# Graph attention and a mixture of experts: shared passes for two norms' variances, a shorter scale block, and a reordered ramp

### What is the reference?

```python
x = x + gnn(layernorm(x), adj, W, a)
x = x + ffn(layernorm(x), Wg, bg, W1, W3, W2)

def gnn(h, adj, W, a):
    Wh = h @ W
    e = leaky_relu(Wh @ a[:256] + swapaxes(Wh @ a[256:], 1, 2), 0.2)
    attention = softmax(where(adj > 0.5, e, -9e15), axis=1)
    return elu(einsum('bst,bto->bso', attention, Wh))

def ffn(x, Wg, bg, W1, W3, W2):
    top_vals, top_idx = top_k(x @ Wg + bg, 2)
    gate = scatter(softmax(top_vals), top_idx)
    return sum over experts e: gate[:, e] * ((silu(x @ W1[e]) * (x @ W3[e])) @ W2[e])
```

### Which lines change?

The two norms' statistics go into one tile, and one pass of five operations makes both variances; the sum of means goes to GpSimd, which multiplies it by -0.5. The power of two that `x` is scaled by no longer sits in the second norm's variance: it is applied where the rows are split into halves. The scale block keeps three operations; the sum over two matrices is made once for all experts. Expert 0 is loaded, measured, scaled and split one step earlier. In the preamble the identity comes ahead of the tables, ScalarE loads the exponential's table at the start, the first turn of `x` comes ahead of the score columns, and VectorE takes the first statistics ahead of them. The running token number becomes a table.

```diff
+        def scaled_here(k):
+            return k == 0 or (k % 2 == 1 and k > 1)
 # SyncE, step(q, k)
-                if k % 2 == 1 and here.exists(NG):
+                if scaled_here(k) and here.exists(NG):
                     spread_wmax(here.pair)
                 if Group(q, k + 1).exists(NG):
                     load_adj(Group(q, k + 1))
-                if k % 2 == 0 and here.exists(NG):
+                if k == -1:
+                    load_weights(0)
+                if k % 2 == 0 and k > 0 and here.exists(NG):
                     after(sp, wlo_ready, 3 * here.pair)
                     load_weights(here.pair)
 # GpSimd: the affine_selects of ident, eye64 and lower now ahead of the iotas
...
 # GpSimd, rstds(front, back)
-                    pool.wait_ge(var1_ready, front.number + 1)
-                if back.exists(NG):
-                    pool.wait_ge(var2_ready, back.number + 1)
                 if front.exists(NG) or back.exists(NG):
+                    pool.wait_ge(var_ready, front.number + 1)
                     v.tensor_tensor(rs[par][:, cols], ve[par][:, cols], half[:, cols], ALU.pow)\
                         .then_inc(rstd_ready, 1)
                 if back.exists(NG):
+                    v.tensor_tensor(nms[back.slot2][:], msum[back.slot2][:], half[:, 0:G], ALU.mult).then_inc(nms_ready, 1)
+                    pool.wait_ge(nms_ready, back.number + 1)
                     pool.wait_ge(rstd_ready, back.number + 4)
-                    v.tensor_tensor(nmr2[back.slot2][:], nm2[back.slot2][:], rs2[back.slot2], ALU.mult)\
+                    v.tensor_tensor(nmr2[back.slot2][:], nms[back.slot2][:], rs2[back.slot2], ALU.mult)\
                         .then_inc(nmr2_ready, 1)
 # ScalarE
             act.wait_ge(dve_set, 14)
+            v.activation(scale_probe[:], ones8[:, 0:1], ACT.Exp)
...
-                if k % 2 == 1 and here.exists(NG):
+                if scaled_here(k) and here.exists(NG):
                     split_weights(here.pair, 0)
...
-                v.activation(xhi[s][:, :, 0:n * P], tokens(ps_xt[:], KD, n), ACT.Copy).then_inc(xhi_ready, 1)
+                v.activation(xhi[s][:, :, 0:n * P], tokens(ps_xt[:], KD, n), ACT.Copy, scale=XS).then_inc(xhi_ready, 1)
 # VectorE
             def norm_variances(front, back):
...
+                w = slice(0 if front.exists(NG) else 1, 2 if back.exists(NG) else 1)
...
+                if back.exists(NG):
+                    c2.settle()
+                    c2.tick(v.tensor_tensor(msum[back.slot2][:], stats[:, 1, :, 1], stats[:, 1, :, 4], ALU.add))
+                    c2.end()
+                gap, left, sq, rest = (spread[:, i, w, :] for i in range(4))
+                cv.tick(v.tensor_tensor(gap, stats[:, w, :, 1], stats[:, w, :, 4], ALU.subtract))
+                cv.tick(v.tensor_tensor(left, stats[:, w, :, 2], stats[:, w, :, 5], ALU.add))
+                cv.settle()
+                cv.tick(v.scalar_tensor_tensor(out=sq, in0=gap, scalar=0.25, in1=gap, op0=ALU.mult, op1=ALU.mult))
+                cv.tick(v.tensor_scalar(rest, left, 1.0 / D, EPS, ALU.mult, ALU.add))
+                cv.settle()
+                if back.exists(NG):
+                    c2.settle()
+                after(dve, rstd_ready, front.number - 1)
+                v.tensor_tensor(ve[front.slot2][:].rearrange("p (a j) -> p a j", a=2)[:, w, :], sq, rest, ALU.add)\
+                    .then_inc(var_ready, 1)
 # weights_scale, after the reduction
-                cw.link(v.tensor_scalar(wmaxc[:], wmaxa[:], 1e-30, None, ALU.max))
-                cw.link(v.tensor_scalar(ebits[:], wmaxc[:].bitcast(I32), 0x7F800000, None, ALU.bitwise_and))
-                cw.link(v.tensor_copy(ebf[:], ebits[:]))
-                cw.link(v.tensor_tensor(hbf[:], ebf[:, 0:1], ebf[:, 1:2], ALU.add))
+                cw.link(v.tensor_scalar(ebits[:], wmaxa[:].bitcast(I32), 0x7F800000, None, ALU.bitwise_and))
+                cw.link(v.tensor_scalar(ebf[:], ebits[:], 27.0 * 2 ** 23, None, ALU.max))
                 v.tensor_scalar(sbits[:, bass.ds(it, 1), :].rearrange("p a b -> p (a b)"), ebf[:], -1.0,
                                 268.0 * 2 ** 23, ALU.mult, ALU.add).then_inc(wscale_ready, 1)
-                cw.link(v.tensor_scalar(hbf2[:], hbf[:], -1.0, 378.0 * 2 ** 23, ALU.mult, ALU.add))
-                v.tensor_scalar(hbits[:, bass.ds(it, 1)], hbf2[:], 200.0 * 2 ** 23, 2.0 ** 23, ALU.min, ALU.max)\
-                    .then_inc(hbits_ready, 1)
 # step(q, k)
-                if not odd and Group(q, k - 2).exists(NG):
-                    weights_low(Group(q, k - 2).pair, 2)
+                if k == 1:
+                    weights_low(0, 2)
+                ready = Group(q, k - 2)
+                if not odd and ready.exists(NG) and not (ready.known and ready.number == 0):
+                    weights_low(ready.pair, 2)
...
-                if odd and here.exists(NG):
+                if scaled_here(k) and here.exists(NG):
                     weights_scale(here.pair)
...
                 norm_variances(after_next, back)
+                if k == -2:
+                    score_columns()
+                if k == -1:
+                    weights_max(0)
                 if front.exists(NG):
                     diagonal(front)
...
-                if odd and here.exists(NG):
+                if scaled_here(k) and here.exists(NG):
                     weights_low(here.pair, 0)
                     weights_low(here.pair, 1)
-                if not odd and here.exists(NG):
+                if not odd and k > 0 and here.exists(NG):
                     weights_max(here.pair)
...
 # x_low, in the second stage
-                v.tensor_tensor(xlo[s][:, :, 0:n * P], tokens(ps_xt[:], KD, n), xhi[s][:, :, 0:n * P],
-                                ALU.subtract).then_inc(xlo_ready, 1)
+                v.scalar_tensor_tensor(out=xlo[s][:, :, 0:n * P], in0=tokens(ps_xt[:], KD, n), scalar=XS,
+                                       in1=xhi[s][:, :, 0:n * P], op0=ALU.mult, op1=ALU.subtract).then_inc(xlo_ready, 1)
 # TensorE: the four matmuls of the score columns now behind the first turn
+            turn_x(Group(0, 0), 0)
+            pe.wait_ge(wT_copied, KD)
...
```

More of the change, by code:

```diff
@@ L142, in gat_moe_kernel @@
         rev = sb("rev", [P, 2 * G, NE])
-        tok = sb("tok", [P, 2 * G])
+        tok = sb("tok", [P, NPAIR, 2 * G])
         tio = sb("tio", [P, NT + 1])
@@ L168, in gat_moe_kernel @@
         ebf = sb("ebf", [P, 3])
-        hbf = sb("hbf", [P, 1])
-        hbf2 = sb("hbf2", [P, 1])
-        wmaxc = sb("wmaxc", [P, 3])
+        hsum = sb("hsum", [P, NE])
         hbits = sb("hbits", [P, NE], I32)
@@ L175, in gat_moe_kernel @@
         adjs = [sb(f"adjs{i}", [S, 2 * G, S]) for i in range(2)]
[L176 to L180, removed]
+        stats = sb("stats", [P, 2, G, 6])
+        spread = sb("spread", [P, 4, 2, G])
+        msum = [sb(f"msum{i}", [P, G]) for i in range(2)]
+        nms = [sb(f"nms{i}", [P, G]) for i in range(2)]
         ve = [sb(f"ve{i}", [P, 2 * G]) for i in range(2)]
         rs = [sb(f"rs{i}", [P, 2 * G]) for i in range(2)]
-        ve1, rs1 = ([b[i][:, 0:G] for i in range(2)] for b in (ve, rs))
-        ve2, rs2 = ([b[1 - i][:, G:2 * G] for i in range(2)] for b in (ve, rs))
+        rs1 = [rs[i][:, 0:G] for i in range(2)]
+        rs2 = [rs[1 - i][:, G:2 * G] for i in range(2)]
         nmr2 = [sb(f"nmr2{i}", [P, G]) for i in range(2)]
@@ L304, in gat_moe_kernel @@
         chaint = sem("chaint")
-        var1_ready = sem("var1_ready")
+        var_ready = sem("var_ready")
+        nms_ready = sem("nms_ready")
+        chainv = sem("chainv")
         rstd_ready = sem("rstd_ready")
@@ L322, in gat_moe_kernel @@
         x1_ready = sem("x1_ready")
-        var2_ready = sem("var2_ready")
         nmr2_ready = sem("nmr2_ready")
@@ L337, in gat_moe_kernel @@
         picked = sem("picked")
-        hbits_ready = sem("hbits_ready")
         scattered = sems("scattered", 4)
@@ L528, in _ @@
             put(v.memset(lower[:], 1.0))
+            pool.wait_ge(pool_set, 3)
+            v.affine_select(out=ident[:], in_=ident[:], compare_op=ALU.not_equal, fill=1.0, base=0,
+                            pattern=[[-1, P]], channel_multiplier=1).then_inc(consts_ready, 1)
+            v.affine_select(out=eye64[:], in_=eye64[:], compare_op=ALU.not_equal, fill=1.0, base=0,
+                            pattern=[[-1, S]], channel_multiplier=1).then_inc(consts_ready, 1)
+            pool.wait_ge(consts_ready, 2)
+            v.affine_select(out=eye64[:], in_=eye64[:], compare_op=ALU.not_equal, fill=1.0, base=-S,
+                            pattern=[[-1, S]], channel_multiplier=1).then_inc(consts_ready, 1)
+            v.affine_select(out=lower[:], in_=lower[:], compare_op=ALU.is_gt, fill=0.0, base=0,
+                            pattern=[[1, P]], channel_multiplier=-1).then_inc(consts_ready, 1)
+            put(v.memset(half[:], -0.5))
+            put(v.memset(padrow[:], 0.0))
```

(69 more changed lines are left out.)

### What did one profiled run look like?

One profiled execution on the slowest core, in us unless ns is written; L12 is line 12 of the kernel. 1 busy time (PEld: TensorE's weight loads), 2 busy tenths in 40 slices (PEclk: granted clock), 3 DMA queues, 4 the chain that ended last, 5 costly groups with the idle time before them and its releaser, 6 DMA issues.

```text
span 921.2 us, 23308 instructions
## 1 busy us (share of the span) xinstructions
PE 804.1 (87%) x6536; PEld 693.4 (75%) x6537; DVE 619.3 (67%) x1813; ACT 372.0 (40%) x743; POOL 501.3 (54%) x489
## 2 busy tenths in 40 slices
PE   6797877877875349999999999999999999899993
PEld 4565755665654249898999989989889989789982
DVE  3589998899898856665666556556665565576652
ACT  1466555565564223333343333333333333234330
POOL 4032486676687774554554545555555455465554
PEclk9979997988895569999999999999999999999997
DMA  5152563565554562332332323323323233143211
GB/s 183 15 165 67 161 238 126 175 200 164 180 174 124 191 196 88 97 98 82 107 96 87 102 69 94 98 76 90 93 84 92 72 100 100 53 117 108 74 64 57
DMA packets 76842, 104.99 MB, mean 114 GB/s; under 512 B 20206, under 2 KB 59246, under 8 KB 76786
## 3 DMA queue, kind: packets, MB, share of 16 engines
q1 hardware_dynamic: 56434, 52.63, 20.6%
q0 software_dynamic: 19776, 50.63, 16.0%
q10 hardware_dynamic: 576, 1.07, 0.3%
HBM read 61.50 MB, written 46.45 MB: 117 GB/s over the span
## 4 chain that ended last, share of the span: by engine, by line
DMA 30%; PE 29%; DVE 17%; issue 14%; POOL 5%; POOLq 2%; SPq 1%; ACT 1%; DVEq 1%; ACTq 0%
DMA xs<-out_dram,yidx 11%; PE bank L1454 6%; PE bank L1456 6%; PE bank L1455 6%; DMA out_dram<-xs,yidx 5%; DMA wst<-in_L_ffn_W_dram 5%; DMA wtops<-wtop 3%; DVE wmax L1035 3%; PE bank L1481 3%; PE bank L1482 3%; PE bank L1483 3%; DVE wall L1056 3%; DMA wtop<-wmax 2%; POOL out_dram L648 2%; DVE xs L1242 2%
## 5 line engine op out<-in xcount | busy, mean ns | idle before, releaser
L1454 PE MATMUL bank<-rows,wall 128*128 128x256 f16 (+1 forms) x1136 | 298.9, 268 | 4.4 <-DVE xs L1226 4.4
L1455 PE MATMUL bank<-rows,wall 128*128 128x256 f16 (+1 forms) x1136 | 298.8, 268 | 0.0
L1456 PE MATMUL bank<-rows,wall 128*128 128x256 f16 (+1 forms) x1136 | 298.8, 268 | 0.0
L648 POOL DMA_INDIRECT out_dram<-xs,yidx x128 | 130.0, 1016 | 154.3 <-DVE xs L1242 130.7
L784 ACT ACTIVATE exh<-xs 128x512 f16<-128x512 f32 (+1 forms) x142 | 86.4, 609 | 293.2 <-DVE xs L1226 289.0
L639 POOL DMA_INDIRECT xs<-out_dram,yidx x128 | 138.0, 1078 | 76.6 <-DMA out_dram<-xs,yidx 38.6
L586 POOL DMA_INDIRECT disp<-rows,idx x128 | 134.5, 1051 | 47.8 <-issue 46.0
L1242 DVE SCALAR_TENSOR_TENSOR xs<-bank,gate,xs 128x256 f32<-128x256 f32 (+1 forms) x142 | 66.1, 469 | 125.2 <-DMA xs<-out_dram,yidx 104.5
L1481 PE MATMUL bank<-wall,exh 128*128 x540 | 147.3, 273 | 0.7
L1482 PE MATMUL bank<-wall,exh 128*128 x540 | 147.3, 273 | 0.0
L1483 PE MATMUL bank<-wall,uu 128*128 x540 | 147.2, 273 | 0.0
(11 more groups left out here) (207 smaller groups left out, 1212.2 us busy)
## 6 DMA issues: line engine op xcount, KB each, us to landing
wst<-in_L_ffn_W_dram SPq DMA_DIRECT2D x24, 512.0 KB
x1s<-disp SPq DMA_DIRECT2D x36, 260.0 KB
xs<-in_x_dram SPq DMA_DIRECT2D x16, 512.0 KB, 5.0
out_dram<-x1s SPq DMA_DIRECT2D x16, 512.0 KB, 5.1
whs<-disp SPq DMA_DIRECT2D x28, 260.0 KB, 2.9
adjs<-in_adj_dram SPq DMA_DIRECT2D x16, 128.0 KB, 4.2
disp<-rows,idx POOLq DMA_INDIRECT x128
xs<-out_dram,yidx POOLq DMA_INDIRECT x128, 2.8
```

The costliest lines, as they stand in the source:

```text
L648: v.indirect_dma_start(out_rows, bass.IndirectOffsetOnAxis(ap=tokens_of(t)[:, j:j + 1], axis=0), yr[t % 2][:, j, :], None, bounds_check=T - 1,
L1454: v.matmul(dst, hi, xh[:, k, :], start=(k == 0), stop=False)
L1455: v.matmul(dst, hi, xl[:, k, :], start=False, stop=False)
L1456: last = v.matmul(dst, lo, xh[:, k, :], start=False, stop=(k == KD - 1))
```

### What were the times without the change?

| | |
|---|---|
| time, median of 3 runs | 929.25 us (928.74 to 929.32) |
| the profiled execution's own time | 922.97 us |
| its span | 921.2 us |
| busy: PE, PEld | 804.1 us (87%), 693.4 us (75%) |
| busy: DVE, ACT, POOL | 619.3 us (67%), 372.0 us (40%), 501.3 us (54%) |

### Did it help?

Change in run time: -1.3%.

The changed kernel takes 916.17 us (median of 4 runs, 914.16 to 916.6) beside 929.29 us before: a ratio of 0.9868, 95% interval 0.9835 to 0.9901, so 13.1 us faster with bounds of 9.2 and 15.3. The traced executions are nearer to each other: spans of 921.2 us before and 912.4 after. The traced execution of before was quicker (922.97 us) than its timed ones (928.7 to 930.5), so the traces can place 8.8 us of the 13.1.

What follows compares the result with a forecast made beforehand. VectorE's order was taken to bound the attention stage, whose end moves the kernel's end. Savings of 3 + 7.5 + 8.4 = 18.9 us were taken as 17, giving 912.5 us, range 905 to 921.

Steps and rivals of the forecast that it cites:

- the ramp: Preamble and first three steps, before the later pairs: reordering and handling the first expert earlier save 10.5 us.
- steps 0 to 2: First three steps of the attention stage: first expert's maximum, scale and splits move a step earlier, saving 7.5 us.
- this limit: In steps 1 and 2, once shortened, TensorE and ScalarE may limit; so 17 us was taken, not 18.9.
- The early weights: Start of kernel: 1.5 MB of weights might hold back first x tiles and first projection; 20 us there gives 931.
- the saving in each later pair of groups: Seven later pairs: scale block saves 0.9 us, variance block 0.3 us, 1.2 a pair, 8.4 us in all.

Runs made afterwards that it cites:

- ramp and scale block: Kernel before plus reordered preamble, earlier first expert and shorter scale block; variances in separate passes and running token number kept: 911.91 us beside 920.12, ratio 0.9906.

### Why was the prediction right on the ramp and wrong on the loop?

Predicted were 912.5 us (905 to 921) and a gain of 17 us. Measured were 916.17 us and 13.1 us, and 6.0 us when both kernels were timed again on another chip (914.13 beside 920.12). **The main cause of the gain is the ramp**: with the preamble's order and the earlier first expert alone, the kernel took 910.31 us beside 921.36; with the shared variance pass, the shorter scale block and the token table (the small operations) alone, 922.01 us. The preamble and the first expert were not run apart. That 916.17 us came so near to 912.5 is in part luck. With nothing for the shorter blocks in the loop, the prediction's own sum gives 918.75 us, also inside its range, and against the second measurement its 17 us are nearly three times too many.

**The ramp (3 us forecast for the preamble, 7.5 for steps 0 to 2 with the first expert's weights handled earlier) was sized right in sum.** The lead at the second expert's scale block is 10.2 us. It splits otherwise than forecast. Up to the first diagonal 5.86 us were won (25.32 to 19.46 us), not 3. The first two pairs of projections in the chain of waits before

```profile
15.63 3.81 PE bank L1359 x8
...
20.97 3.81 PE bank L1359 x8
```

and after

```profile
12.00 3.80 PE bank L1357 x8
...
16.91 2.01 PE bank L1357 x8
```

The first starts 3.63 us earlier, and the second then took 2.01 us for 3.81. The granted clock reads 1.00 in both kernels there, and one of the three kernels with the preamble of before had the 2.01 us too, so that part does not come from the new order alone. Steps 0 to 2 gave 4.35 us, not 7.5: in step 2 the scores now wait 3.06 us for TensorE. The prediction named this limit, and took less than 2 us off for it.

**The early weights delayed nothing.** The way to a slower kernel that was named, the 1.5 MB ahead of the third x tile, did not happen: the first statistics, the first maximum (13.93 us) and the third tile's statistics (21.40 us) ran without idle time ahead of them. (The 931 us named for 20 us of such delay would be 932.5 by the prediction's own 912.5.)

**The step that failed is the saving in each later pair of groups.** It took what VectorE saves there, 0.9 us in the scale block and 0.3 us in the variances, off the kernel's time, seven times: 8.4 us. With the small operations alone the kernel took 922.01 us beside 921.36, a ratio of 0.9998 (0.9975 to 1.002). It went wrong in three places.

First, the shared pass saves no time on VectorE. The timeline of VectorE before, from the start of the last two statistics to the diagonal:

```profile
79.94 0.75 DVE L890 BATCH_NORM_STATS2 st<-x1s 128x6 f32<-128x256 f32 x2
80.61 0.15 DVE L862 TENSOR_TENSOR sm<-st 128x4 f32<-128x4 f32 x1
80.68 0.16 DVE L863 TENSOR_TENSOR sm<-st 128x4 f32<-128x4 f32 x1
80.75 0.16 DVE L861 TENSOR_TENSOR sm<-st 128x4 f32<-128x4 f32 x1
...
81.34 0.28 DVE L873 TENSOR_TENSOR ve<-sm 128x4 f32<-128x4 f32 x2
81.53 0.43 DVE L896 TENSOR_TENSOR diag<-eye,whs 128x256 f32<-128x256 f32 x1
```

and of the changed kernel:

```profile
69.08 0.75 DVE L869 BATCH_NORM_STATS2 stats<-x1s 128x6 f32<-128x256 f32 x2
69.94 0.17 DVE L934 TENSOR_TENSOR msum<-stats 128x4 f32<-128x4 f32 x1
70.02 0.17 DVE L937 TENSOR_TENSOR spread<-stats 128x8 f32<-128x8 f32 x1
70.10 0.17 DVE L938 TENSOR_TENSOR spread<-stats 128x8 f32<-128x8 f32 x1
70.30 0.17 DVE L940 SCALAR_TENSOR_TENSOR spread<-spread 128x8 f32<-128x8 f32 x1
70.39 0.17 DVE L941 TENSOR_SCALAR spread<-spread 128x8 f32<-128x8 f32 x1
70.59 0.17 DVE L946 TENSOR_TENSOR ve<-spread 128x8 f32<-128x8 f32 x1
70.67 0.42 DVE L875 TENSOR_TENSOR diag<-eye,whs 128x256 f32<-128x256 f32 x1
```

Both stretches last 1.59 us, with twelve operations and with six; over the 14 steps that do both norms they last 1.56 to 1.83 us before and 1.59 to 2.18 after. Independent operations start 0.07 to 0.09 us apart. One that waits for the result just written starts 0.20 us after it (70.10 to 70.30, 70.39 to 70.59), and the first sum now waits for the statistics. The two separate sets of before filled each other's waits. The prediction measured from the first sum to the diagonal: that part did shrink, from 0.92 to 0.73 us, but the first sum now starts 0.19 us later behind the statistics. The Trainium skill, "VectorE: DVE Perf Modes", section "Rules for kernel authors", advises: "Minimize op *count*, not sems". In this stretch the trace does not bear that out: half the operations took the same 1.59 us, and here the measurement decides. Alone, the shared pass and the token table made the kernel 3.5 us slower (924.89 us beside 921.36), at a granted clock of 0.915 beside 0.923; why is open.

Second, the scale block, from the first operation behind its reduction to the next residual, went from 1.43 to 0.77 us: 0.66 saved, for 0.9.

Third, and most of it: the six pairs between the second and the eighth expert's scale block are not bound by the sum of VectorE's work. In the changed kernel VectorE has 5.9 us less to do in them (185.21 to 179.35 us), and they took 206.9 us for 210.0, and 210.7 us when traced again. With the ramp alone, and 184.9 us of work for VectorE, they took 207.2. Waits of VectorE over the six pairs (total us, times, longest), before:

```profile
DVE wmaxa L1041 <- DMA wtops<-wtop: 13.6, 7, 2.9
DVE wmax L1035 <- DMA wst<-in_L_ffn_W_dram: 4.0, 6, 1.2
```

in the changed kernel:

```profile
DVE wmaxa L1040 <- DMA wtops<-wtop: 12.3, 7, 2.5
DVE ee L882 <- PE bank L1331: 2.5, 2, 1.5
```

and when it was traced again:

```profile
DVE wmaxa L1040 <- DMA wtops<-wtop: 9.4, 5, 2.6
DVE ee L882 <- PE bank L1331: 7.7, 2, 5.4
DVE wmax L1034 <- DMA wst<-in_L_ffn_W_dram: 2.2, 4, 0.8
DVE ve L946 <- DVE spread L941: 1.6, 8, 0.2
```

The wait for TensorE's scores, which the trace of before does not have in these pairs, differs between the two traces of one kernel. One part of it goes with TensorE's clock. The longest single wait of the second trace is

```profile
270.96 0.42 DVE L882 TENSOR_TENSOR ee<-bank,whs 128x256 f32<-128x256 f32 x1 [5.44 <-PE bank L1331]
```

The granted clock there, from 254 to 275 us, is 0.50, the lower of its two levels (1.2 GHz); TensorE was busy for 1.18 us of the four from 247 on, still at 1.00, and the clock fell in the three from 251 on. From 257.48 us to these scores TensorE works without a gap, and its eight projection matmuls take 3.81 us. The two other kernels with a wait of over 3 us at this place (3.93 us with the small operations alone, 3.80 with ramp and scale block) had 0.50 there as well. Over the six pairs the granted clock is 0.88 in the trace of before and 0.81 to 0.86 in the seven others, and the matmuls are busy for 162.3 us before and for 166.4 in both traces of the changed kernel. Over whole executions it is not lower with the small operations alone (0.9235 in the mean of ten, 0.9227 in nineteen of before), so that the change itself lowers the clock is not shown. The prediction had no term for it.

Another part is the order of work on SyncE and GpSimd. The chain of waits of the changed kernel, first trace (start, length, what):

```profile
126.18 3.72 DMA wtop<-wmax
130.57 3.92 DMA adjs<-in_adj_dram
134.68 0.54 POOL adjs L580
...
148.14 2.60 POOL rs L567
151.49 0.61 ACT xT L694
152.21 3.66 PE bank L1357 x8
155.90 0.48 ACT whs L704
156.75 3.36 DVE wmax L1034
```

SyncE issues the adjacency load behind the store and the broadcast of the maxima. GpSimd waits for that tile, then does eight scatters, and only then the reciprocal roots by which ScalarE scales the projections; at the end of it VectorE waits 0.42 us for ScalarE and 1.45 us for the scores. This order is not new, and GpSimd waits less for the tile than before: 43.6 us over the six pairs before, 35.0 in the changed kernel. With the adjacency load issued first it waited 14.8 us and the six pairs took 204.7 us, the least of eight traces. But that kernel ran in 908.23 us beside 921.36, a ratio of 0.9861, and the changed kernel's are 0.9868 and 0.9931, so a gain in time from the order is not shown. How the missing 8.4 us divide among clock, order and the other waits stays open.

**Behind the pairs** the prediction carried the lead to the end unchanged, and the trace loses some of it twice. First, GpSimd works without a pause of over 0.54 us from the last adjacency tile on. The timeline of GpSimd and of TensorE's first tile, before:

```profile
268.59 1.92 POOL L577 TENSOR_SCALAR adjs<-adjs 64x512 f32<-64x512 f32 x1
...
332.77 1.09 PE L1441 MATMUL bank<-ident,x1s 128*128 128x128 f32 x4 [19.35 <-DMA x1s<-disp]
```

and after:

```profile
257.40 1.93 POOL L580 TENSOR_SCALAR adjs<-adjs 64x512 f32<-64x512 f32 x1
...
321.66 1.09 PE L1449 MATMUL bank<-ident,x1s 128*128 128x128 f32 x4 [19.75 <-DMA x1s<-disp]
```

64.2 and 64.3 us lie between the two: the first tile follows GpSimd's lead of 11.2 us and not the 13.3 us that VectorE has at the eighth expert. Second, the experts' tiles took 590.7 us for 588.4. In the traces, three kernels whose tiles split the rows as before took 587.0 to 588.4 us from the first tile on, and the five traces with the scaled split, which also have the shared pass and the token table, took 589.4 to 592.0. The prediction counted nothing there. VectorE's split operation lasts 661 ns before and 660 after, so what the 2 to 3 us are was not isolated.

### What carries over to other kernels?

Time won in a ramp, ahead of a loop in which several engines run in step, can stay (here 10.2 us at the second expert, 8.8 at the end); time taken off one engine inside the loop counts only as far as the other engines' orders let it, and a busy share of 88% (185.2 of 210.0 us) does not show that it will. Before small operations are merged, count the waits between dependent ones: the second set that is merged away may be what filled them. Compare more than one trace of a kernel before a wait is explained: here one wait was 2.5 us in one and 7.7 in the other, with the lower clock in it. Look also for a queue on which a load stands behind a wait that it does not need: issuing it first took GpSimd's waits from 35.0 to 14.8 us, though a shorter time was not shown.

### What did the runs show of the hardware?

- Operations of 4 or 8 elements a partition on VectorE start 0.07 to 0.09 us apart when independent, and 0.20 us behind the last one whose result they wait for.
- Most of GpSimd's indirect scatters follow each other at 1.28 us (0.97 us busy and 0.30 us of issue). 42 of them start in the 64 us from the last adjacency tile to the first expert's tile, and the chain of waits runs through them to the start of the second stage.
- Eight fp32 projection matmuls took 3.81 us or 2.01 us at the same place in the first 25 us, while the granted clock read 1.00 in both; what decides it was not found. At a granted clock of 0.50 they took 3.81 us as well (257.48 us in the second trace of the changed kernel).
- The kernel before took 929.29, 921.36 and 920.12 us on three occasions, a spread of 9 us beside gains of 6.0 to 13.1.
